# Local attention in overlapping key tiles: 96 new queries for each tile of 128 keys

### What does this kernel compute?

```python
def local_gqa_attn(x, wq, wk, wv, wo):
    q = split_heads(x @ wq, H)          # H = 16 heads of HD = 8
    k = split_heads(x @ wk, KVH)        # KVH = 4
    v = split_heads(x @ wv, KVH)
    q, k = (rope(q, BASE_L), rope(k, BASE_L))
    q, k = (qk_norm(q), qk_norm(k))
    k, v = (repeat_kv(k), repeat_kv(v))
    i = jnp.arange(x.shape[1])
    diff = i[:, None] - i[None, :]
    mask = (diff >= 0) & (diff < WIN)   # WIN = 32
    return merge_heads(sdpa(q, k, v, mask)) @ wo

x = x + global_latent_attn(rmsnorm(x, norm1_w), g_wq, g_kv_down, g_k_up, g_v_up, g_wo)
x = x + local_gqa_attn(rmsnorm(x, norm2_w), l_wq, l_wk, l_wv, l_wo)
```

### Which lines change?

A local key tile still has 128 keys, but the tiles now start 96 keys apart (0, 96, ..., 864, and 896), so that each serves only queries whose whole window lies in it: 128 queries for the first, 96 for each of the next nine, 32 for the last. The 1024 queries are then exactly two units of 512 columns. Seven of the eleven tiles start off a multiple of 128; their values are copied to the new partition offsets by six transfers for each phase. A value slot is 32 columns wide instead of 48. The tick tables are set anew for the shorter count of units, and the spread of some phases is issued at an earlier turn. The diff, without the new step table of phases 5 to 7 and of the state, the memsets and the moved helper `spread`:

```diff
+NEW_KEYS = P - WINDOW_A
+LOCAL_KEYS = tuple(range(0, S - P, NEW_KEYS)) + (S - P,)
+LOCAL_TILES = len(LOCAL_KEYS)
+MOVED = [i for i, key in enumerate(LOCAL_KEYS) if key % P]
+STRIP = WINDOW_A + 5 * NEW_KEYS + WINDOW_A
...
-            *[(keep.local_mask[:, i * SPAN_A:(i + 1) * SPAN_A], dram["local_mask"][:, 0, :]) for i in range(3)],
+            (keep.local_mask[:, 0:P], dram["local_mask"][:, 0, 0:P]),
+            (keep.local_mask[:, P:P + 4 * NEW_KEYS].rearrange("p (i c) -> p i c", i=4),
+             widen(dram["local_mask"][:, :, WINDOW_A:P], [P, 4, NEW_KEYS])),
+            (keep.local_mask[:, P + 4 * NEW_KEYS:], dram["local_mask"][:, 0, NEW_KEYS:P]),
...
-LOCAL_UNITS = ((0, 1, 2), (3, 4, 5), (6, 7))
-OPENS = ((0, 6), (0, 3))
-CLOSES = ((2, 5), (3, 7))
+LOCAL_UNITS = ((0, 1, 2, 3, 4), (5, 6, 7, 8, 9, 10))
+OPENS = ((0, 6), (0, 5))
+CLOSES = ((2, 5), (4, 10))
+SPREAD_TURNS = {GROUP * p - (0 if p < len(PHASES) // 2 else 1 if p == len(PHASES) - 1 else 3): p
+                for p in range(1, len(PHASES))}
+SHIFT_TURNS = {GROUP * p - 1: p for p in range(len(PHASES) // 2, len(PHASES))}
...
-QKV_AT = (-12, 2, 32, 53, 82, 101, 126, 153)
-OUT_AT = ((24, 41, 62, 69), (74, 88, 93, 96), (99, 114, 117, 123), (130, 147, 150, 151),
-          (165, 169, 174, 175), (177, 178, 183, 184), (185, 187, 192, 195))
-POST_AT = (176, 185)
+QKV_AT = (-12, 2, 32, 53, 82, 101, 126, 152)
+OUT_AT = ((24, 41, 62, 69), (74, 88, 93, 96), (99, 114, 117, 123), (130, 147, 149, 150),
+          (157, 160, 163, 164), (165, 167, 169, 170), (172, 174, 177, 178))
+POST_AT = (166, 172)
...
-FIRST_TICK, LAST_TICK = -12, 197
+FIRST_TICK, LAST_TICK = -12, 180
...
-                    out.append((p, r, [(kt, kt * P, min(SPAN_A, S - kt * P), i * SPAN_A, kt // 4)
-                                       for i, kt in enumerate(kts)]))
+                    pieces, at = [], 0
+                    for kt in kts:
+                        q0, q1 = (LOCAL_KEYS[i - 1] + P if i else 0 for i in (kt, kt + 1))
+                        pieces.append((kt, q0, q1 - q0, at, q0 // CHUNK))
+                        at += q1 - q0
+                    out.append((p, r, pieces))
...
-        return probs[:, n % E_BUFS, head, 0:width_of(UNITS[n][2])]
+        return probs[:, n % E_BUFS, head, :]
+
+    def local_seen(mask, n):
+        at = WINDOW_A if UNITS[n][2][0][0] else 0
+        return mask[:, at:at + CHUNK]
+
+    def v_dims(p, tiles):
+        by_tile = v[:, p % 4, 0:TILES * V_TILE].rearrange("p (t g c) -> p t g c", t=TILES, g=KV_HEADS)
+        return by_tile[:, tiles, :, V_AT:V_AT + HEAD_DIM]
+
+    def v_of(p, kt, g, shift):
+
+        buf, tile = v[:, p % 4], kt
+        if PHASES[p][0] == 1:
+            if kt in MOVED:
+                buf, tile = v_moved[:, p % 2], MOVED.index(kt)
+            else:
+                tile = LOCAL_KEYS[kt] // P
+        at = tile * V_TILE + g * V_SLOT + shift
+        return buf[:, at:at + V_PAD]
...
+            def shift_values(p):
+
+                sp.wait_ge(v_ready, 2 * (p + 1))
+                if p - 2 >= len(PHASES) // 2:
+                    sp.wait_ge(pv_done, last_unit[GROUP * (p - 1) - 1] + 1)
+                tiles = lambda buf, count: buf[:, 0:count * V_TILE].rearrange("p (t c) -> p t c", t=count)
+                src, dst = tiles(v[:, p % 4], TILES), tiles(v_moved[:, p % 2], len(MOVED))
+                for i in range(PARTS):
+                    t0, off = divmod(LOCAL_KEYS[MOVED[i]], P)
+                    count = len(MOVED[i::PARTS])
+                    sp.dma_start(dst[0:P - off, i::PARTS],
+                                 src[off:P, t0:t0 + 3 * count - 2:3]).then_inc(v_shifted, 16)
+                    sp.dma_start(dst[P - off:P, i::PARTS],
+                                 src[0:off, t0 + 1:t0 + 3 * count - 1:3]).then_inc(v_shifted, 16)
...
+                if turn in SPREAD_TURNS:
+                    spread(SPREAD_TURNS[turn])
+                if turn in SHIFT_TURNS:
+                    shift_values(SHIFT_TURNS[turn])
...
                 if a == 1:
 
                     T.matmul(psum[:, banks[0]:banks[0] + width_of(pieces)], keep.ident_bf[:],
-                             keep.local_bf[:, 0:width_of(pieces)], start=True, stop=True, skip_group_check=True)
+                             local_seen(keep.local_bf, n), start=True, stop=True, skip_group_check=True)
                 for kt, q0, width, at, ch in pieces:
+                    key = LOCAL_KEYS[kt] if a else kt * P
                     for i in range(2):
                         rows = slice(64 * i, 64 * (i + 1))
                         ins = T.matmul(psum[:, banks[i] + at:banks[i] + at + width],
-                                       k_parts[rows, p % 3, j, kt * P:(kt + 1) * P], q_stack[rows, turn % 2, j, q0:q0 + width],
+                                       k_parts[rows, p % 3, j, key:key + P], q_stack[rows, turn % 2, j, q0:q0 + width],
...
-                        elif j == (i == len(pieces) - 1):
-                            for cc in range(2):
-                                lo, hi = max(q0, cc * BANK), min(q0 + width, (cc + 1) * BANK)
-                                if lo < hi:
-                                    halves[j].append((kt, cc, lo, hi, at + lo - q0))
+                        elif j == (i >= 3):
+                            halves[j].append((kt, ch, q0, q0 + width, at))
...
+                        if a == 1:
+                            pe.wait_ge(v_shifted, 16 * 2 * PARTS * (p + 1 - len(PHASES) // 2))
...
-                                       v[:, p % 4, kt, g, shift:shift + V_PAD],
+                                       v_of(p, kt, g, shift),
...
-                        c.did(V.tensor_tensor(rows, rows, keep.local_mask[:, 0:width_of(UNITS[n][2])], ALU.mult), masked)
+                        c.did(V.tensor_tensor(rows, rows, local_seen(keep.local_mask, n), ALU.mult), masked)
...
-        k.v = k.sb("v", [P, 4, TILES, KV_HEADS, V_WIDE])
+        k.v = k.sb("v", [P, 4, TILES * V_TILE + V_AT])
+        k.v_moved = k.sb("v_moved", [P, 2, len(MOVED) * V_TILE + V_AT])
```

More of the change, by code:

```diff
@@ L247, in _ @@
                 c.did(pool.memset(keep.xs[:, :, S:S + 2], 0.0))
[L249 to L252, removed]
+                wide = att.v[:, :, 0:TILES * V_TILE].rearrange("p i (t c) -> p i t c", c=V_SLOT)
+                c.did(pool.memset(wide[:, :, :, 0:V_AT], 0.0))
+                c.did(pool.memset(wide[:, :, :, V_AT + HEAD_DIM:V_AT + HEAD_DIM + 1], 1.0))
+                c.did(pool.memset(wide[:, :, :, V_AT + HEAD_DIM + 1:], 0.0))
+                c.did(pool.memset(att.v[:, :, TILES * V_TILE:], 0.0))
+                c.did(pool.memset(att.v_moved[:, :, len(MOVED) * V_TILE:], 0.0))
                 pool.wait_ge(loaded, 16 * len(loads))
@@ L270 @@
 CHUNK = BANK
-V_WIDE = 48
 V_AT = 16
+V_SLOT = 32
+V_TILE = KV_HEADS * V_SLOT
 GLOBAL_UNITS = (((0, 0),), ((3, 0), (1, 0)), ((2, 0), (6, 1)), ((0, 1),), ((1, 1),), ((2, 1),), ((3, 1),),
                 ((4, 1),), ((7, 1), (5, 1)))
-LOCAL_UNITS = ((0, 1, 2), (3, 4, 5), (6, 7))
-OPENS = ((0, 6), (0, 3))
-CLOSES = ((2, 5), (3, 7))
+LOCAL_UNITS = ((0, 1, 2, 3, 4), (5, 6, 7, 8, 9, 10))
[4 more added lines that the diff above has]
+SHIFT_TURNS = {GROUP * p - 1: p for p in range(len(PHASES) // 2, len(PHASES))}
 LN_AT = (None, -5, 13, 29)
-QKV_AT = (-12, 2, 32, 53, 82, 101, 126, 153)
-OUT_AT = ((24, 41, 62, 69), (74, 88, 93, 96), (99, 114, 117, 123), (130, 147, 150, 151),
-          (165, 169, 174, 175), (177, 178, 183, 184), (185, 187, 192, 195))
-POST_AT = (176, 185)
+QKV_AT = (-12, 2, 32, 53, 82, 101, 126, 152)
+OUT_AT = ((24, 41, 62, 69), (74, 88, 93, 96), (99, 114, 117, 123), (130, 147, 149, 150),
+          (157, 160, 163, 164), (165, 167, 169, 170), (172, 174, 177, 178))
+POST_AT = (166, 172)
 FIRST = dict(square=0, transpose=0, reduce=0, evacuate=1, roots=1, refine=1, project0=2, project1=2, copy0=3, scale0=3,
@@ L307 @@
                   scale0=18, project1=18, copy1=18, scale1=19, head_square=19, cos=19, head_reduce=19, sin=20, add=20,
[L308 to L317, removed]
+                  head_roots=22, newton=27, rotate=28, k_split=30, q_transpose=30, q_hi=30, q_lo=31, k_transpose=32,
+                  k_hi=33, k_lo=33),
+             dict(square=0, reduce=9, transpose=9, evacuate=10, roots=10, refine=10, project0=11, copy0=11,
+                  scale0=12, project1=12, copy1=12, head_square=13, scale1=13, cos=13, head_reduce=15, sin=16,
+                  head_roots=17, newton=18, add=17, rotate=19, k_split=20, q_transpose=22, q_hi=22, q_lo=23,
+                  k_transpose=25, k_hi=25, k_lo=26),
+             dict(square=0, transpose=0, reduce=1, evacuate=1, roots=2, refine=2, project0=2, copy0=2, scale0=3,
+                  project1=3, copy1=3, cos=4, scale1=4, head_square=4, head_reduce=5, sin=6, head_roots=6, add=7,
+                  newton=7, rotate=8, k_split=9, q_transpose=9, q_hi=9, q_lo=10, k_transpose=10, k_hi=10,
+                  k_lo=11))
 URGENT = (0, len(PHASES) - 1)
@@ L321 @@
```

(27 more changed lines are left out.)

### What does the profiler show before the change?

One profiled execution on the slowest core, in us unless ns is written; L12 is line 12 of the kernel. 1 busy time (PEld: TensorE's weight loads), 2 busy tenths in 40 slices (PEclk: granted clock), 3 DMA queues, 4 the chain that ended last, 5 costly groups with the idle time before them and its releaser, 6 DMA issues.

```text
span 1261.9 us, 36707 instructions
## 1 busy us (share of the span) xinstructions
PE 1141.8 (90%) x15602; PEld 693.7 (55%) x15602; DVE 987.2 (78%) x1556; ACT 830.2 (66%) x1229; POOL 444.9 (35%) x582
## 2 busy tenths in 40 slices
PE   4488889898989999778999999999999999999985
PEld 3133434344435655455666666676666666666662
DVE  7869685877768888896887887788778877887755
ACT  3498898989887867545556655665666566656541
POOL 2203221211206448855533433333333333333310
PEclk8599999999999989998999999999999999999997
DMA  3114120020213331100210110111111111111102
GB/s 106 34 25 137 50 91 35 18 101 18 69 51 135 119 134 69 50 18 20 82 24 22 30 30 16 26 30 24 24 27 23 28 23 27 28 23 28 27 6 67
DMA packets 37329, 59.78 MB, mean 47 GB/s; under 512 B 6416, under 2 KB 12464, under 8 KB 37168
## 3 DMA queue, kind: packets, MB, share of 16 engines
q1 hardware_dynamic: 35760, 56.61, 15.3%
q10 hardware_dynamic: 1408, 0.84, 0.3%
HBM read 22.58 MB, written 16.78 MB: 31 GB/s over the span
## 4 chain that ended last, share of the span: by engine, by line
PE 51%; DVE 4%; ACT 2%; issue 1%; DVEq 0%; ACTq 0%
PE psum L1327 9%; PE psum L1463 7%; PE psum L1416 6%; PE psum L1438 5%; PE psum L1402 5%; PE psum L1337 4%; PE psum L1347 4%; PE psum L1489 3%; PE psum L1424 2%; PE psum L1387 2%; PE psum L1359 2%; ACT ffn_probs L1646 2%; PE psum L1393 1%; PE psum L1367 1%; PE psum L1455 1%
## 5 line engine op out<-in xcount | busy, mean ns | idle before, releaser
L818 ACT ACTIVATE att_probs<-psum 128x1024 f32<-128x1024 f32 (+2 forms) x384 | 350.7, 988 | 44.5 <-PE psum L673 44.3
L1757 POOL TENSOR_TENSOR ffn_rot<-ffn_rot,ffn_rot_sin 128x512 f32<-128x512 f32 x128 | 160.2, 1273 | 372.5 <-DVE ffn_rot L1788 372.5
L717 PE MATMUL psum<-att_probs,att_v 128*32 128x256 f32 (+3 forms) x3712 | 201.4, 343 | 6.5 <-DVE att_probs L1010 3.2
L673 PE MATMUL psum<-att_q_stack,att_k_parts 64*128 64x512 bf16 (+4 forms) x1280 | 142.1, 296 | 41.8 <-ACT att_probs L818 30.4
L717 PEld LDWEIGHTS psum<-att_probs,att_v 128*32 128x32 f32 x3712 | 96.1, 110 | 72.0 <-issue 41.8
L1010 DVE TENSOR_TENSOR att_probs<-att_probs,att_causal_mask 128x1024 f32<-128x1024 f32 (+1 forms) x80 | 95.9, 1214 | 35.3 <-ACT att_probs L818 35.2
L673 PEld LDWEIGHTS psum<-att_q_stack,att_k_parts 64*128 64x128 bf16 x1280 | 43.5, 94 | 144.5 <-ACT att_probs L818 104.0
L1639 ACT ACTIVATE ffn_max_t<-psum 68x128 bf16<-68x128 bf16 x64 | 17.5, 273 | 156.8 <-PE psum L1375 156.7
L1646 ACT ACTIVATE ffn_probs<-psum 128x1024 f32<-128x1024 f32 x64 | 65.6, 1025 | 59.1 <-PE psum L1402 59.1
L1608 ACT ACTIVATE ffn_sq<-psum 128x512 f32<-128x512 f32 x128 | 74.7, 595 | 22.0 <-PE psum L1327 21.1
L604 POOL TENSOR_TENSOR att_rot<-att_qk 128x1280 f32<-128x1280 f32 x6 | 16.5, 2756 | 204.9 <-ACT att_qk L849 204.9
(11 more groups left out here) (222 smaller groups left out, 2443.1 us busy)
## 6 DMA issues: line engine op xcount, KB each, us to landing
ffn_v_back<-ffn_v SPq DMA_DIRECT2D x120, 130.0 KB, 2.4
att_q_stack<-q_rows SPq DMA_DIRECT2D x28, 512.0 KB, 3.6
q_rows<-att_q_high SPq DMA_DIRECT2D x21, 256.0 KB, 4.5
q_rows<-att_q_mid SPq DMA_DIRECT2D x21, 256.0 KB, 4.2
q_rows<-att_q_low SPq DMA_DIRECT2D x14, 256.0 KB, 4.0
xres<-in_hidden SPq DMA_DIRECT2D x4, 512.0 KB, 6.1
out<-ffn_qk_t SPq DMA_DIRECT2D x3, 512.0 KB, 3.2
tail_f_wqkv<-in_f_wqkv SPq DMA_DIRECT2D x1, 768.0 KB, 4.5
```

The source lines that it names most:

```text
L673: ins = T.matmul(psum[:, banks[i] + at:banks[i] + at + width], k_parts[rows, p % 3, j, kt * P:(kt + 1) * P], q_stack[rows, turn % 2, j, q0 ...
L717: ins = T.matmul(psum[32 * g:32 * g + V_PAD, (4 + cc) * BANK + lo - cc * BANK: (4 + cc) * BANK + hi - cc * BANK], v[:, p % 4, kt, g, shift ...
L818: act.activation(probs[:, n % E_BUFS, 2 * j:2 * j + 2, 0:width], ps2((step % 2) * 2).rearrange("p (h c) -> p h c", h=2)[:, :, 0:width], AC ...
L1757: steps.did(pool.tensor_tensor(out, out, halves(k.rot_sin[:, n % 2, :])[:, :, 1 - half, :], ALU.add), g["added"] if half else None)
```

### How long did it take before?

| what | before |
|---|---|
| median of 3 runs | 1262.74 us |
| the profiled execution | 1263.66 us, span 1261.9 us |
| PE busy | 1141.8 us (90%) |
| DVE busy | 987.2 us (78%) |
| ACT busy | 830.2 us (66%) |
| POOL busy | 444.9 us (35%) |
| exponentials of attention (ACT), all | 384, 350.7 us |
| mask products on POOL in local attention | 48, 64.8 us |
| value matmuls (PE), all | 3712, 201.4 us |

### What happened to the run time?

New time over old: 0.9967, so close to no change.

The changed kernel takes 1258.42 us (median of 9 runs, 1257.58 to 1262.15) against 1262.74 us for the kernel before: ratio 0.9967, 95% interval 0.9954 to 0.9981, 4.3 us faster. 10.2 us had been forecast. In all that follows one execution is left out of its run's median: with the mask matmul doubled in the new tiles it took 1829.89 us at a mean granted clock of 0.56, and the profile of that run is of this execution and is not used.

What follows compares the result with a forecast made beforehand. The prediction took TensorE's columns to bound local attention: values some 0.55 us and score steps 0.1 to 0.2 us a turn, near 0.7 in all, 11 us over 16 turns, less 1 us for VectorE, giving 1252.5 us, range 1246 to 1260.

Steps and rivals of the forecast that it cites:

- There PE sets the time: Local attention, about 388 to 520 us: TensorE bounds it, 18.47 of 20 us busy, so its columns count.
- DVE's mask product ... should not take the lead: Local attention: VectorE's mask product loses the same 18% of columns and should not become the bound.
- 1 us was taken off for it: Local attention: 1 us deducted from the forecast gain for stretches in which VectorE binds.
- The slower rival of the prediction: Last phase's side work: 16 ticks instead of 27, VectorE delivers queries late, TensorE idles; 1268 us, slower chance 0.08.
- a turn's score steps: Local attention, two steps a turn: mask falls 0.1 us a step, scores about unchanged; 0.1 to 0.2 us a turn.
- The scores do not: Local score matmuls: 22 of 96 columns instead of 16, each with its own weights; no change to a small loss.
- The values' term: Local value matmuls: 224 columns less save 0.33 us, one group less 0.25, together some 0.55 us a turn.
- fixed gap of 0.25 us a group: Local value matmuls: of 0.96 us spacing for 480 columns, some 0.25 is fixed; one group less saves it.
- should cost nothing: Value transfers and earlier spreads: they leave well ahead of their use, so no cost.
- The handover: Thin stretch at the handover, TensorE busy 11.52 of 20 us: hangs on VectorE and stays.

### Why was the prediction wrong?

The prediction had the direction right and held the time in its range, but the gain came out at 4.3 us instead of 10.2. The step that failed is its first, "There PE sets the time", by which a saving of TensorE was counted one to one in the local stage. In its place the runs showed that 5.8 of 16.3 added us of TensorE lengthened the kernel before, and that some 17 of the 21 us which the change saves on TensorE became idle time.

**What bounds the local stage.** The prediction read TensorE's 92% busy in a 20 us stretch as a bound and priced the change by TensorE's columns, one to one. In that same stretch VectorE was busier, 18.76 us against 18.47. A direct test says that TensorE did not bind. With the local mask matmuls of the kernel before issued twice, 16.3 us more of TensorE, the kernel went from 1263.8 to 1269.6 us: 36% showed. TensorE then was 133.7 us busy in the 134 of the stage, against 126.1 in the kernel before. In the first 78 us of the stage 9.6 us of added TensorE work delayed the transposes of the last phase's queries by 1.4 us. VectorE was busy for 70.1 of those 78 us in the kernel before, and TensorE stood for 2.15 us behind a mask product that VectorE did after the last phase's rotation. That VectorE's ordered list and the chain through it paced this part is read from these rows; no run shows it by itself.

**The main cause of the small gain** is that TensorE's saved time fell into waits. The new tiles save 1.3 us of TensorE a turn, some 21 us over the 16 local turns. Over the same 134 us its busy time went down by an estimated 17.3 us (126.1 to 108.8, with the 31 mask matmuls filled in that have no record in the trace) and its idle time up by as much (7.9 to 25.2). The largest single waits are 7.4 and 4.3 us before transposes of rotated queries, 3.4 us on a mask product of GpSimd and 3.3 us on sums that VectorE copies. What the first two end on is the PSUM banks that all transposes of side work share: VectorE reads the output sums before them out late in its list. For the 4.3 us wait the queries had been ready for over 9 us; of the 7.4 us wait all but the last 2.1 us also waited for the rotation. With VectorE's mask product left out of the changed kernel the wait before the last phase's transposes still was 4.8 us, with VectorE's rotary work of that phase left out 4.9 us. The granted clock over the two parts of the stage was 0.93 and 0.94 where it had been 0.96 and 1.00, which cost a further part. The last phase's query transposes start only 3.2 us earlier, and the kernel ends 3.7 us earlier in its span.

**"DVE's mask product ... should not take the lead"; 1 us was taken off for it.** Its 48 products of 480 and 288 columns (32.9 + 10.9 us) became 32 of 512 (36.4 us), 7.4 us less. Over the whole execution VectorE's busy time fell by 9.6 us (987.2 to 977.6), so nearly all its other work stayed, and now lies in 32 units instead of 48. From 440 to 460 us VectorE was busy for 19.3 us and TensorE for an estimated 10.7; elsewhere in the stage VectorE waited 19.3 us for exponentials. Each engine runs a fixed list unit by unit, so a unit lasts about as long as its slowest list, and longer units with lumpier side work lose time on both sides. This reading fits the rows; no run changed the number of units alone. Leaving out VectorE's mask product gained 8.6 to 10 us in the changed kernel and 7.3 us in the kernel before, so VectorE's volume alone does not tell the two apart, and no single engine's load does. Leaving out 6.7 us of VectorE's rotary work in the last phase gained 2 to 3.5 us in the changed kernel; VectorE, done sooner, then waited 2.3 us for the next unit's exponential.

**The slower rival of the prediction** was that VectorE delivers the last phase's queries late, so that TensorE stands idle for more than it gained (1268 us, all slower outcomes at 0.08). The kernel did not become slower, but the delay came: the rotation reached TensorE late, and most of the 7.4 us wait is due to it. It ate part of the gain instead of all of it. The sum had 1 us for all stretches in which VectorE binds.

**TensorE's saved time was underestimated.** The prediction gave a turn's score steps 0.1 to 0.2 us: a little for the mask matmuls, nothing for the scores ("The scores do not" fall). Both fall: 10 or 12 matmuls over 512 columns take 0.33 us a step, as the mask does, and a turn's mask and score matmuls each went from 1.7 to 1.3 us. The values' term came out right, 0.5 us a turn where 0.55 was forecast, though its fixed gap of 0.25 us a group stands in no spacing: groups of 480 and 288 columns take 0.95 and 0.63 us from start to start, which leaves about 0.15. In all the saving is about 1.3 us a turn where 0.7 was forecast. By luck two errors of opposite sign, the price of columns too low and the share of them that shows much too high, kept the time in the range.

**Transfers "should cost nothing".** Nearly: TensorE waited once, 1.6 us, on a gather that stands in SyncE's queue behind the last spread and the six value copies, each 0.61 to 0.64 us to issue. Moving the last phase's transposes two units later made that wait 6.0 us, put the transposes behind one more user of the shared PSUM banks (a wait of 3.9 us) and made the kernel some 9 us slower, so that placement had no room.

**The handover** stayed as forecast: TensorE is busy for 11.47 of 20 us there after, 11.52 before.

The Trainium skill, Perfetto Trace Analysis, section "Identifying the Most-Contended Engine", says that the busy share of matmuls is no good measure of how near TensorE is to its limit, while for VectorE the busy share is fair. The runs agree in part: a stage 94% busy (126.1 of 134 us) took up 16.3 us more of matmuls for 5.8 us of time. But 7.6 us of them went into idle time that the busy share did show, and a part came back through the clock.

Left open: whether other tick tables or PSUM banks of their own for the query transposes would turn more of the 25 idle us into time. The one placement tried lost some 9 us. How the 4.3 us divides between TensorE's columns and VectorE's, and what the lower clock cost, is not separated either.

### What carries over to other kernels?

- Before pricing a saving one to one, ask what an addition of the same kind would cost. Doubling a harmless instruction of the engine in question is a cheap test of whether it binds, and here one engine's 93% beside another's 90% went with savings and additions of which only a part showed. Take the price of the added instruction from its own trace: it was 0.20 us, not the 0.31 that was charged.
- Before reading a large idle time from one trace, count the records of the engine against its weight loads: here 31 missing matmuls made 25 idle us look like 31.6.
- When a wait ends, look at which semaphore ended it. Transposes that seemed to wait for their data waited for the banks that they write to.
- Where engines run fixed lists side by side, fewer and longer units also mean fewer places to put the side work. Price the densest stretch of the other engine's list: here 20 us of VectorE between the cosines and the rotation, laid in four units, where it had been laid in five.
- The start-to-start spacing of two different groups holds a fixed part (here 0.11 of 0.31 us) that a repeated instruction does not pay.

### What did the runs show of the hardware?

VectorE and GpSimd hold each other up. A mask product of VectorE over 512 columns takes 0.68 us when GpSimd rests and 1.76 us when one of GpSimd started just before it. Started just ahead of GpSimd's it takes 0.69 us, and GpSimd's takes 1.78 us instead of 1.28. The timeline of after on VectorE:

```profile
412.42 0.69 DVE L1063 TENSOR_TENSOR att_probs<-att_probs,att_local_mask 128x512 f32<-128x512 f32 x1 [1.61 <-ACT att_probs L876]
...
436.28 1.76 DVE L1063 TENSOR_TENSOR att_probs<-att_probs,att_local_mask 128x512 f32<-128x512 f32 x1
...
442.22 0.68 DVE L1063 TENSOR_TENSOR att_probs<-att_probs,att_local_mask 128x512 f32<-128x512 f32 x1
```

and on GpSimd:

```profile
412.47 1.78 POOL L644 TENSOR_TENSOR att_probs<-att_probs,att_local_mask 128x512 f32<-128x512 f32 x1 [2.21 <-ACT att_probs L876]
...
436.20 1.28 POOL L644 TENSOR_TENSOR att_probs<-att_probs,att_local_mask 128x512 f32<-128x512 f32 x1 [1.19 <-ACT att_probs L876]
```

In the second pair GpSimd's product ends at 437.48 us and VectorE's at 438.04, 0.56 us later, not far from its whole length of 0.68 us alone. The Trainium skill, SBUF — State Buffer, section "Who interferes with whom", describes an exclusive lock on a port pair that the two share; these two pairs of rows agree. The two engines' products wait for exponentials of the same unit and often start together; the mean of VectorE's was 1.145 us.

The granted clock fell behind idle stretches. After the wait of 3.4 us that ends at 508.36 us, a group of 24 value matmuls took 1.19 us where it takes 0.68 to 0.70 at full clock, and the 20 us from 500 on ran at 0.83. In the kernel before, the 5 us from 455 on ran at 0.50 behind the wait of 2.15 us that ends at 453.94. With the kernel before kept busy by doubled matmuls the clock stayed at 1.00 through the stage, where it was 0.96 over the first 78 us. So part of what the added matmuls cost came back as clock: 0.04 of 78 us is an estimated 3 us.
